# Starting the first row recurrence earlier, and moving the last gate and the second recurrence's opening into the output loop, in a fused transformer kernel

## The chip, the cores and the metric

The kernel runs on one core of one Trainium2 chip. The metric is the device time of one execution in microseconds (us), median of several runs. A core has TensorE (PE: matmuls and transposes), VectorE (DVE), ScalarE (ACT), GpSimd (POOL) and SyncE (SP), which here issues the DMA transfers. Each engine works through its own list of instructions in order; a semaphore wait holds up everything behind it on that engine.

## The reference, cut to what matters

The input x is 8 batches of 512 rows of 512 floats. Four sublayers follow each other: a lightning attention, a feed-forward, a causal softmax attention, and a gated "thought" layer. Each adds a layer norm of its result to x. The part that the change touches is the last sublayer and the attention before it:

```python
x = x + _layernorm(_L1_attn_ref(_layernorm(x, axis=-1), ...), axis=-1)
x = x + _layernorm(_L1_ffn_ref(_layernorm(x, axis=-1), ...), axis=-1)
...
x_norm = layer_norm(x, in_gamma, in_beta)
thought = x_norm[:, -1, :] @ agg_w + agg_b
for _ in range(K_STEPS):                       # K_STEPS = 4
    t = layer_norm(thought, pn_gamma, pn_beta)
    t = jax.nn.gelu(t @ d1_w + d1_b, approximate=False)
    thought = thought + (t @ d2_w + d2_b)
broadcast = (thought @ bc_w + bc_b)[:, None, :]
gate = jax.nn.sigmoid(x @ gate_w + gate_b)
out = x + gate * broadcast
return layer_norm(out, out_gamma, out_beta)
```

The thought of a batch depends only on its last row, so four steps in sequence run on a handful of rows, each step with a 512 x 2048 and a 2048 x 512 product.

## The kernel before

The work is a pipeline over passes n = 0 to 8, each of 48 **slots**. A pass runs the lightning attention of batch n beside the softmax attention of batch n-1. In the last pass only the softmax attention of batch 7 is left: `scores` (PE), mask and maximum (DVE), exponentials (ACT), a causal mask (POOL) and the value products, one or two pieces a slot in slots 5 to 36, then the transposes of its result (slot 39) and the product with `wo1` (slots 41 to 44). The order on every engine is written out by hand: each engine's function runs the same slots.

The thought recurrence is run twice, by `rows_work(run, p)`, which issues on each engine whatever `row_places` puts at position p.

- **Run 0** takes the last rows of batches 0 to 6 together. Its positions are half slots of the last pass (p = 2s and 2s+1). An opening comes first (`stat1`, `stat2`, `norm` on DVE, transposes `T` and the product `agg` on PE, `thought` on DVE), then four steps. In a step DVE does `norm`, PE `T`, DVE `in` (a copy from PSUM), PE `d1a` and `d1b` (halves of the 512 x 2048 product), DVE `bias`, ACT gelu, PE `tr` (transposes), DVE `hid`, PE `d2a` and `d2b`, DVE `part`, PE `sum`, DVE `add`. After the last step come `T`, `in`, the product `bc` and `out` on DVE, which writes `dsc`.
- **Run 1** takes batch 7's row, after the last pass. Its positions belong to the **output loop** over 32 tiles of 128 rows (4 per batch): tile k has positions 2k and 2k+1.

`ROWS_FROM` and `ROWS_PERIOD` are the first position and the distance between steps of the two runs, `ROWS_DVE` and `ROWS_PE` the offsets within a step. The first `d1a` of run 0 waits for all nine weight loads of `row_feed` (four of `d2w`, four of `d1w`, `bcw`), which SP issues at the slots of `FEED_AT`; those of `d1w` wait for the last gate product of batch 6 (PE, slots 1 to 4).

After the last pass PE transposes batch 7's rows (`front_of`), and then forms the four products of batch 7's gate (`gate_product`, 12 matmuls of 512 columns each; bias on DVE by `gate_in`, sigmoid on ACT by `gate`). Run 1's opening stands between these at negative positions. Then three `fin_row` broadcast a batch's thought into PSUM, and the output loop begins. For a tile, DVE multiplies gate by broadcast (L1962, "gated"), PE adds two operands in PSUM (L2427 and L2428, "pair"), DVE, POOL and ACT normalise twice, and SP sends the tile out. Inputs of a batch for the loop come by `fin_load(b)` into a ring of three (`FIN_RING`). Batch 0's are issued in the last slot; those of batches 1 and 2 behind this line on SP's list:

```python
sp.wait_ge(*gate1.need(NB - 1, NT - 1))
for b in range(1, FIN_RING):
    fin_load(b)
```

Of the kernel before, what the change touches and what calls it, by code (L numbers as in the profile page):

```python
# [92 lines left out]
ROWS_FROM, ROWS_PERIOD = (8, -10), (15, 12)  # L93
ROWS_DVE = [dict(norm=0, **{"in": 2}, bias=5, hid=8, part=11, add=13), dict(norm=0, **{"in": 1}, bias=4, hid=6, part=8, add=10)]
ROWS_PE = [dict(T=1, d1a=3, d1b=4, tr=7, d2a=9, d2b=10, sum=12), dict(T=0, d1a=1, d1b=2, tr=5, d2a=6, d2b=7, sum=8)]
# [96 lines left out]
FEED_AT = {**{m: 4 + m for m in range(4)}, **{5 + m: m for m in range(4)}, 9: 8}  # L192
# [113 lines left out]
def build(nc, x, raw_f, raw_i, gate_scale, up_scale, down_scale, rope1_tables, causal, identity_b,  # L306
# [8 lines left out]
    with ExitStack() as ctx:  # L315
# [575 lines left out]
        def _(pool):  # L891
# [92 lines left out]
            for n in range(NB + 1):  # L984
# [45 lines left out]
                for s in range(SLOTS):  # L1030
# [7 lines left out]
                    if c >= 0:  # L1038
                        if s == PREPARE0:
                            layout_low(c, 0)  # L1040
                        for i_ in steps_at(s):
                            if prepare_at(i_) is not None:
                                layout_low(c, prepare_at(i_))
                            if quad2(i_):
                                mask_group(c, i_)
                        if n == NB:
                            for p in (2 * s, 2 * s + 1):
                                rows_work(0, p)
# [19 lines left out]
            for p in sorted(p for p in ROWS_AT[1][3] if p < 0):  # L1068
                rows_work(1, p)
# [28 lines left out]
        def _(act):  # L1098
# [258 lines left out]
            gate(NB - 1)  # L1357

# [20 lines left out]
            for k in range(NF + 2):  # L1379
                if k + 3 < NF:  # L1380
                    fin_first(k + 3)
                if 0 <= k - 2 < NF:
                    fin_last(k - 2)
                if k < NF:

                    for p in (2 * k + 1, 2 * k + 2):
                        rows_work(1, p)
# [3 lines left out]
        def _(dve):  # L1391
# [544 lines left out]
            for m, p in enumerate(sorted(p for p in ROWS_AT[1][0] if p < 0)):  # L1936
                rows_work(1, p)
                if m:
                    gate_in(NB - 1, m - 1, FB[m - 1])

# [10 lines left out]
            for k in range(NF + 2):  # L1951
# [26 lines left out]
                if 0 <= mid < NF:  # L1978
# [3 lines left out]
                        .then_inc(*fin_scaled.hit(mid))  # L1982
                if new < NF:
                    rows_work(1, 2 * new + 1)

        @block.tensor
        def _(pe):
# [418 lines left out]
            ahead = sorted(p for p in ROWS_AT[1][1] if p < 0)  # L2406
            for m in range(NT):
                gate_product(NB - 1, m, FB[m], YnT, gatew)
                if m < 2:
                    rows_work(1, ahead[m])  # L2410

# [9 lines left out]
            for k in range(NF):  # L2421
                if k == NF - NT:
# [122 lines left out]
```

## Time and profile before

| what | value |
|---|---|
| median of 3 runs | 3875.98 us (3874.77 to 3876.49) |
| the profiled execution, its own time | 3875.49 us |
| its span, first to last instruction | 3873.6 us |
| mean granted TensorE clock | 0.972 |
| last pass, VectorE's first mask to its last reciprocal of the softmax | 3463.98 to 3637.45 us |
| output loop, from its first row on VectorE (the first tile's gated product) to the end | 3705.03 to 3873.6 us |

Times within the span count from its start. A row of a timeline gives the start, the duration, the engine, the line of the kernel, the operation with its names, and in brackets how long the engine was idle before it and what ended that.

### The profile page before, as it was taken

How to read it: one execution, taken by the hardware profiler on the slowest of the kernel's cores; microseconds unless marked ns; L12 is line 12 of the kernel's file. 1: busy time of each engine (PE TensorE's matmuls, PEld its weight loads, DVE VectorE, ACT ScalarE, POOL GpSimd, SP SyncE). 2: the span in 40 equal slices, each digit the busy share in tenths (PEclk: the TensorE clock that was granted, in tenths of full speed). 3: DMA queues.
4: the chain of work that ended last, by engine and by line, in shares of the span. 5: the costliest groups of instructions: out<-in, count | busy, mean ns of one | idle time of the engine just before them, and what ended most of it. 6: DMA issues, size and time to landing. Idle time of an engine off the chain costs nothing.

```text
span 3873.6 us, 51710 instructions
## 1 busy us (share of the span) xinstructions
PE 3614.9 (93%) x18752; PEld 2656.7 (69%) x18752; DVE 2558.6 (66%) x4102; ACT 1502.3 (39%) x2327; POOL 1501.3 (39%) x1846
## 2 busy tenths in 40 slices
PE   6878999999999999999999999999999999978787
PEld 5756786687767886687767786687767786654432
DVE  6755677567764776567765776567765777467568
ACT  5523434434242534434243434344243434314323
POOL 3421562246323552245323552255223552231237
PEclk9989999999999999999999999999999999978888
DMA  6567533254324533353335433454325442350232
GB/s 248 182 223 283 193 124 142 101 216 157 131 104 171 188 116 141 127 205 136 133 108 195 164 140 117 152 187 143 139 88 211 142 159 87 120 187 23 77 112 106
DMA packets 173800, 579.03 MB, mean 149 GB/s; under 512 B 14727, under 2 KB 14983, under 8 KB 168174
## 3 DMA queue, kind: packets, MB, share of 16 engines
q1 hardware_dynamic: 169854, 568.38, 40.8%
q10 hardware_dynamic: 3696, 7.34, 0.5%
q8 instruction: 153, 2.51, 0.3%
q14 instruction: 97, 0.79, 0.1%
HBM read 490.21 MB, written 84.93 MB: 148 GB/s over the span
## 4 chain that ended last, share of the span: by engine, by line
PE 59%; DVE 23%; issue 7%; POOL 5%; ACT 3%; DMA 3%; SPq 0%; DVEq 0%; ACTq 0%; POOLq 0%
PE ps_P L2019 21%; PE ps_Y L2019 9%; PE ps_E L2019 6%; PE ps_O L2019 4%; PE ps_O L2256 4%; PE ps_T L2225 3%; PE ps_T L2019 2%; PE ps_E L2239 2%; DVE roped L1451 2%; DVE pf L1513 2%; DVE row_max L1656 2%; DVE ps_T L1649 2%; DVE stats L1417 1%; DVE roped L1445 1%; POOL X L910 1%
## 5 line engine op out<-in xcount | busy, mean ns | idle before, releaser
L2019 PE MATMUL ps_P<-XnT_hi,w_ring 128*128 128x512 f32 x3328 | 1071.4, 403 | 42.3 <-DVE hf L1676 10.7
L2019 PEld LDWEIGHTS ps_P<-XnT_hi,w_ring 128*128 128x128 f32 x3328 | 600.1, 189 | 211.6 <-issue 77.3
L2019 PE MATMUL ps_P<-XnT_lo,w_ring 128*128 128x512 f32 x1664 | 653.6, 393 | 0.0
L1036 POOL TENSOR_TENSOR hT_lo<-hf,hT_hi 128x512 fp32r<-128x512 f32 x128 | 164.8, 1287 | 871.4 <-ACT hT_hi L1100 871.4
L1252 ACT ACTIVATE probs<-ps_E 128x1024 f32<-128x1024 f32 x320 | 328.2, 1026 | 395.3 <-PE ps_E L2239 394.8
L917 POOL TENSOR_TENSOR pT_lo<-pf,pT_hi 128x512 fp32r<-128x512 f32 x256 | 346.4, 1365 | 302.4 <-ACT pT_hi L1100 302.4
L1656 DVE TENSOR_REDUCE row_max<-ps_T 128x2 fp32r<-128x768 f32 (+3 forms) x448 | 399.9, 916 | 11.0
L1649 DVE TENSOR_TENSOR ps_T<-ps_T,mask 128x512 f32<-128x512 f32 (+1 forms) x320 | 188.1, 588 | 301.3 <-PE ps_T L2225 299.5
L2019 PEld LDWEIGHTS ps_P<-XnT_lo,w_ring 128*128 128x128 f32 x1664 | 314.5, 189 | 69.8
L2019 PE MATMUL ps_Y<-w_big,hT_hi 128*128 128x512 f32 x848 | 312.8, 414 | 13.3 <-POOL hT_lo L1036 7.7
L928 POOL TENSOR_TENSOR sines<-swapped,sinT 128x512 f32<-128x512 f32 x160 | 224.8, 1405 | 172.2 <-ACT swapped L1100 166.0
L1100 ACT ACTIVATE pT_hi<-pf 128x512 fp32r<-128x512 f32 x256 | 161.5, 632 | 289.7 <-DVE pf L1513 289.5
L1100 ACT ACTIVATE swapped<-ps_P 64x512 f32<-64x512 f32 x320 | 189.8, 593 | 188.0 <-PE ps_P L2019 106.2
L972 POOL TENSOR_SCALAR_AFFINE_SELECT probs<-probs 128x512 f32<-128x512 f32 x256 | 159.6, 638 | 239.8 <-ACT probs L1252 238.9
L1513 DVE TENSOR_TENSOR pf<-ps_T,dec 128x512 f32<-128x512 f32 x256 | 172.4, 688 | 119.3 <-POOL pT_lo L917 100.6
L2019 PEld LDWEIGHTS ps_Y<-w_big,hT_hi 128*128 128x128 f32 x848 | 159.0, 187 | 81.5 <-issue 16.4
L2225 PE MATMUL ps_T<-KT,QT 64*128 64x256 f32 (+3 forms) x1024 | 164.5, 379 | 42.1 <-DVE row_max L1656 40.5
L2019 PE MATMUL ps_Y<-w_big,oT_hi 128*128 128x512 f32 x512 | 171.9, 397 | 10.7 <-DVE y_acc L1490 6.3
L1666 DVE SCALAR_TENSOR_TENSOR silu<-silu,ps_P 128x512 f32<-128x512 f32 x128 | 87.5, 684 | 141.3 <-ACT silu L1346 141.3
L1445 DVE TENSOR_TENSOR roped<-ps_P,cosT 128x512 f32<-128x512 f32 x160 | 109.7, 685 | 105.0 <-ACT swapped L1100 104.7
L1451 DVE TENSOR_TENSOR roped<-roped,sines 128x512 f32<-128x512 f32 x160 | 158.3, 990 | 24.0 <-POOL sines L928 24.0
L2019 PE MATMUL ps_O<-w_big,oT_hi 128*128 128x512 f32 x512 | 168.9, 391 | 0.0
(319 smaller groups left out, 7401.6 us busy)
## 6 DMA issues: line engine op xcount, KB each, us to landing
w_ring<-split_dram SPq DMA_DIRECT2D x412, 512.0 KB, 3.4
w_big<-split_dram SPq DMA_DIRECT2D x64, 2048.0 KB, 7.6
dec<-decay SPq DMA_DIRECT2D x32, 1024.0 KB, 5.1
split_dram<-w_ring SPq DMA_DIRECT2D x58, 512.0 KB, 4.5
split_dram<-w_big SPq DMA_DIRECT2D x36, 512.0 KB, 4.4
wo1w<-split_dram SPq DMA_DIRECT2D x8, 2048.0 KB, 7.7
gatew<-split_dram SPq DMA_DIRECT2D x7, 2048.0 KB, 11.0
X<-raw_f SPq DMA_DIRECT2D x46, 256.0 KB, 5.1
```

The costliest lines, as they stand in the source:

```text
L917: pool.tensor_tensor(pT[1][:, k % 4, :], pf[:, k % 2, :], pT[0][:, k % 4, :].bitcast(F32), ALU.subtract).then_inc(*p_lo.hit(n, g, k))
L928: pool.tensor_tensor(sines[:, u % 2, :], swapped[:, u % 2, :], sinT[:, :], ALU.mult)\
L972: pool.affine_select(out=corner, in_=corner, compare_op=ALU.is_ge, fill=0.0, base=0, pattern=[[0, 4], [1, P]], channel_multiplier=-1).then ...
L1036: pool.tensor_tensor(hT[1][:, m % IC, :], hf[:, m % 2, :], hT[0][:, m % IC, :].bitcast(F32), ALU.subtract).then_inc(*h_lo.hit(n, m))
L1100: return act.activation(out_, in_, ACT.Copy)
L1252: act.activation(dst[:, heads_of(ns), :].rearrange("p (b n) i -> p b n i", n=len(ns)), psE[:, :, :].rearrange("p b (n i) -> p b n i", n=le ...
L1451: dve.tensor_tensor(roped[:, u % 3, :], roped[:, u % 3, :], sines[:, u % 2, :], ALU.add)\
L1513: dve.tensor_tensor(out_, in_, table, ALU.mult).then_inc(*p_f.hit(n, g, pf_at(g, k)))
L1649: dve.tensor_tensor(corner.rearrange("p b n (k s) -> p b (n k) s", s=P) if nh == 1 else corner, corner.rearrange("p b n (k s) -> p b (n k) ...
L1656: last = dve.reduce_max(row_max[:, g % 2, block, heads_of(ns)].rearrange("p (b n) -> p b n", n=len(ns)), psT[:, :, at:at + len(ns) * w].re ...
L2019: last = pe.matmul(dst, stat[s_], mov[m_], start=first_ and k == 0, stop=last_ and k == n - 1, **kw)
L2225: last = pe.matmul(dst[q][:, at + m * w:at + (m + 1) * w], QT[rows_, g % 3, pair, cols(block)], KT[rows_, g % 3, 0:w], start=True, stop=True)
```

## The change

There are four edits.

1. Run 0 begins at position 4 instead of 8 and its steps are 14 half slots apart instead of 15. Run 1 begins at position 0 of the output loop instead of ten places before it, its steps are 10 positions (5 tiles) apart instead of 12 (6 tiles), and within a step `bias`, `hid`, `part`, `add`, `tr`, `d2a`, `d2b` and `sum` stand one or two positions earlier.
2. `FEED_AT` issues `bcw` in slot 4, ahead of the `d1w` loads of slots 5 to 8, instead of in slot 9 behind them.
3. POOL's share of run 0 is issued between the two pieces of a slot, where it was behind both.
4. The last gate's four products stand in the output loop's first four tiles on PE, into two banks in turn; `gate_in` stands at the end of these tiles on DVE, and `gate` on ACT behind tile 2's last step. Run 1's opening falls into the same tiles (`stat1` at position 0, `T` at 5, `agg` at 7, `thought` at 9; the first step's `norm` at 10). SP's list is as before, so the loads of batches 1 and 2 stand behind a gate product that is now in tile 3.

```diff
--- before.py
+++ after.py
@@ -90,9 +90,9 @@
 
 
 
-ROWS_FROM, ROWS_PERIOD = (8, -10), (15, 12)
-ROWS_DVE = [dict(norm=0, **{"in": 2}, bias=5, hid=8, part=11, add=13), dict(norm=0, **{"in": 1}, bias=4, hid=6, part=8, add=10)]
-ROWS_PE = [dict(T=1, d1a=3, d1b=4, tr=7, d2a=9, d2b=10, sum=12), dict(T=0, d1a=1, d1b=2, tr=5, d2a=6, d2b=7, sum=8)]
+ROWS_FROM, ROWS_PERIOD = (4, 0), (14, 10)
+ROWS_DVE = [dict(norm=0, **{"in": 2}, bias=5, hid=8, part=11, add=13), dict(norm=0, **{"in": 1}, bias=3, hid=5, part=7, add=8)]
+ROWS_PE = [dict(T=1, d1a=3, d1b=4, tr=7, d2a=9, d2b=10, sum=12), dict(T=0, d1a=1, d1b=2, tr=4, d2a=5, d2b=6, sum=7)]
 
 
 def row_places(run):
@@ -189,7 +189,7 @@
 
 LAST_GATE_AT = (1, 2, 3, 4)
 
-FEED_AT = {**{m: 4 + m for m in range(4)}, **{5 + m: m for m in range(4)}, 9: 8}
+FEED_AT = {**{m: 4 + m for m in range(4)}, 4: 8, **{5 + m: m for m in range(4)}}
 
 MEASURE_X, NORM_X = 30, 36
 FRONT_X, HALVES_X, BANKS_X = (42, 43, 44, 45), (44, 44, 45, 46), ("T0", "T1", "P0", "P1")
@@ -1038,14 +1038,15 @@
                     if c >= 0:
                         if s == PREPARE0:
                             layout_low(c, 0)
-                        for i_ in steps_at(s):
-                            if prepare_at(i_) is not None:
-                                layout_low(c, prepare_at(i_))
-                            if quad2(i_):
-                                mask_group(c, i_)
-                        if n == NB:
-                            for p in (2 * s, 2 * s + 1):
-                                rows_work(0, p)
+                        steps = steps_at(s)
+                        for half, these in enumerate((steps[:1], steps[1:])):
+                            for i_ in these:
+                                if prepare_at(i_) is not None:
+                                    layout_low(c, prepare_at(i_))
+                                if quad2(i_):
+                                    mask_group(c, i_)
+                            if n == NB:
+                                rows_work(0, 2 * s + half)
                         t = s - WO1_AT - 1
                         if 0 <= t < NT:
                             rstds("py", c, t)
@@ -1065,8 +1066,7 @@
             pool.wait_ge(fin_shift, 1)
             pool.tensor_tensor(pd_shift[:, :], pd_shift[:, :], minus_one[:, :].to_broadcast([P, NF]), ALU.mult).then_inc(fin_shift, 1)
 
-            for p in sorted(p for p in ROWS_AT[1][3] if p < 0):
-                rows_work(1, p)
+            rows_work(1, 0)
 
             def fin_rstds(k, m, eps_):
                 n = m * 4 + k % 4
@@ -1354,8 +1354,6 @@
                             front_high("xa", n + 1, t, BANKS_X[t], XnT)
             for t in range(NT):
                 front_high("pd", NB - 1, t, FB[t], YnT)
-            gate(NB - 1)
-
             def fin_first(k):
 
                 b, t = divmod(k, NT)
@@ -1381,6 +1379,8 @@
                     fin_first(k + 3)
                 if 0 <= k - 2 < NF:
                     fin_last(k - 2)
+                if k == NT:
+                    gate(NB - 1)
                 if k < NF:
 
                     for p in (2 * k + 1, 2 * k + 2):
@@ -1933,11 +1933,6 @@
                 front_low("pd", NB - 1, t, FB[t], YnT)
                 if t + 2 < NT:
                     norm_xn("pd", NB - 1, t + 2, xr[:, t + 2, :])
-            for m, p in enumerate(sorted(p for p in ROWS_AT[1][0] if p < 0)):
-                rows_work(1, p)
-                if m:
-                    gate_in(NB - 1, m - 1, FB[m - 1])
-
             def fin_measure(k, m, src, need):
                 n = m * 4 + k % 4
                 dve.wait_ge(*need)
@@ -1980,6 +1975,8 @@
                     dve.wait_ge(*fin_moments[0].need(mid))
                     dve.scalar_tensor_tensor(z, ps[SUM_BANKS[mid % 2]][:, :], moments[:, n, 0:1], gam, ALU.subtract, ALU.mult)\
                         .then_inc(*fin_scaled.hit(mid))
+                if new < NT:
+                    gate_in(NB - 1, new, TB[new % 2])
                 if new < NF:
                     rows_work(1, 2 * new + 1)
 
@@ -2403,12 +2400,6 @@
 
             for t in range(NT):
                 front_of("pd", NB - 1, t, FB[t])
-            ahead = sorted(p for p in ROWS_AT[1][1] if p < 0)
-            for m in range(NT):
-                gate_product(NB - 1, m, FB[m], YnT, gatew)
-                if m < 2:
-                    rows_work(1, ahead[m])
-
 
             def fin_row(b):
                 pe.wait_ge(*row_at(row, int(b == NB - 1), "post", 0, 2))
@@ -2419,6 +2410,8 @@
             for b in range(FIN_RING):
                 fin_row(b)
             for k in range(NF):
+                if k < NT:
+                    gate_product(NB - 1, k, TB[k % 2], YnT, gatew)
                 if k == NF - NT:
                     fin_row(NB - 1)
                 pe.wait_ge(*fin_h_done.need(k))
```

The places on TensorE where the move is seen:

At the end of the last pass, before: value products (`probs,V`), the last step of run 0 (from `tr`, L2314), batch 7's transposes (`y`, L2039), then `wo1`.

```order
L2256 MATMUL ps_O<-probs,V 32x256 x4
L2256 MATMUL ps_O<-probs,V 32x128 x4
L2314 MATMUL ps_P<-ident_dec,X 128x128 x4
L2264 MATMUL ps_Y<-ident_dec,yT 128x128 x4
L2319 MATMUL ps_P<-d2w,hiddenT 32x512 x16
L2325 MATMUL ps_P<-X 32x512
L2295 MATMUL ps_P<-ident_dec,thought 128x32 x4
L2039 MATMUL ps_T<-ident_dec,y 128x128 x8
L2039 MATMUL ps_E<-ident_dec,y 128x128 x8
L2300 MATMUL ps_P<-bcw,X 32x512 x4
L2019 MATMUL ps_E<-wo1w,YnT_hi 128x512
```

The same place after, where run 0's d2 halves (`d2w`), `sum` (`X` alone) and `bc` (`bcw`) stand among value products:

```order
L2316 MATMUL ps_P<-d2w,hiddenT 32x512 x8
L2253 MATMUL ps_O<-probs,V 32x512 x4
L2253 MATMUL ps_O<-probs,V 32x384 x4
L2322 MATMUL ps_P<-X 32x512
L2253 MATMUL ps_O<-probs,V 32x256 x4
L2253 MATMUL ps_O<-probs,V 32x128 x4
L2292 MATMUL ps_P<-ident_dec,thought 128x32 x4
L2261 MATMUL ps_Y<-ident_dec,yT 128x128 x4
L2297 MATMUL ps_P<-bcw,X 32x512 x4
L2036 MATMUL ps_T<-ident_dec,y 128x128 x8
L2036 MATMUL ps_E<-ident_dec,y 128x128 x8
L2016 MATMUL ps_E<-wo1w,YnT_hi 128x512
```

The step's products moved from behind the last values transposed back (`yT`) to ahead of it; `bc` stands ahead of the transposes of `y` instead of behind.

At the output loop's start, before: the end of the fourth gate product, three `fin_row` (`dsc`), the first pair, then step 0's `T` and `d1a`.

```order
L2019 MATMUL ps_E<-gatew,YnT_lo 128x512
L2019 MATMUL ps_E<-gatew,YnT_hi 128x512
L2416 MATMUL ps_P<-dsc,ident_dec 128x512
L2416 MATMUL ps_Y<-dsc,ident_dec 128x512
L2416 MATMUL ps_O<-dsc,ident_dec 128x512
L2427 MATMUL ps_E<-fin_h,ident_dec 128x512
L2428 MATMUL ps_E<-fin,ident_dec 128x512
L2295 MATMUL ps_P<-ident_dec,rows 128x32 x4
L2307 MATMUL ps_P<-d1w,X 32x512 x8
```

After, from the end of the fourth gate product, which follows three pairs:

```order
L2016 MATMUL ps_T<-gatew,YnT_lo 128x512
L2016 MATMUL ps_T<-gatew,YnT_hi 128x512
L2420 MATMUL ps_E<-fin_h,ident_dec 128x512
L2421 MATMUL ps_E<-fin,ident_dec 128x512
L2407 MATMUL ps_P<-dsc,ident_dec 128x512
L2297 MATMUL ps_P<-aggw,X 32x512 x4
L2420 MATMUL ps_E<-fin_h,ident_dec 128x512
L2421 MATMUL ps_E<-fin,ident_dec 128x512
L2420 MATMUL ps_E<-fin_h,ident_dec 128x512
L2421 MATMUL ps_E<-fin,ident_dec 128x512
L2292 MATMUL ps_P<-ident_dec,rows 128x32 x4
L2304 MATMUL ps_P<-d1w,X 32x512 x8
```

Step 0's `T` now stands behind pair 5, and the fourth gate product ahead of pair 3.

Within the second step of run 1, before, from the pair behind `d1a` (the second half of it) to `sum`:

```order
L2428 MATMUL ps_E<-fin,ident_dec 128x512
L2416 MATMUL ps_Y<-dsc,ident_dec 128x512
L2307 MATMUL ps_P<-d1w,X 32x512 x8
L2427 MATMUL ps_E<-fin_h,ident_dec 128x512
L2428 MATMUL ps_E<-fin,ident_dec 128x512
L2314 MATMUL ps_P<-ident_dec,X 128x128 x4
L2427 MATMUL ps_E<-fin_h,ident_dec 128x512
L2428 MATMUL ps_E<-fin,ident_dec 128x512
L2319 MATMUL ps_P<-d2w,hiddenT 32x512 x16
L2427 MATMUL ps_E<-fin_h,ident_dec 128x512
L2428 MATMUL ps_E<-fin,ident_dec 128x512
L2325 MATMUL ps_P<-X 32x512
```

After, the same step from the pair behind `d1a` to `sum`:

```order
L2420 MATMUL ps_E<-fin_h,ident_dec 128x512
L2421 MATMUL ps_E<-fin,ident_dec 128x512
L2407 MATMUL ps_O<-dsc,ident_dec 128x512
L2304 MATMUL ps_P<-d1w,X 32x512 x8
L2420 MATMUL ps_E<-fin_h,ident_dec 128x512
L2421 MATMUL ps_E<-fin,ident_dec 128x512
L2311 MATMUL ps_P<-ident_dec,X 128x128 x4
L2316 MATMUL ps_P<-d2w,hiddenT 32x512 x8
L2420 MATMUL ps_E<-fin_h,ident_dec 128x512
L2421 MATMUL ps_E<-fin,ident_dec 128x512
L2316 MATMUL ps_P<-d2w,hiddenT 32x512 x8
L2322 MATMUL ps_P<-X 32x512
```

From `d1a` to `tr` the order is the same (one pair, a `fin_row`, `d1b`, one pair, `tr`). Behind it the pair between `tr` and `d2` has moved between the two halves of `d2`, which were one run of 16, and the pair between `d2` and `sum` has gone behind `sum`.

## Rows read from the trace of the kernel before

**Rows 1.** The page: share of the chain that ended last, by engine
```profile
PE 59%; DVE 23%; issue 7%; POOL 5%; ACT 3%; DMA 3%; SPq 0%; DVEq 0%; ACTq 0%; POOLq 0%
```

**Rows 2.** Chain that ended last, 3640 to 3712: start us, us, what
```profile
3639.78 4.42 PE ps_P L2319 x28
...
3651.51 4.14 PE ps_P L2300 x8
...
3655.64 11.12 PE ps_E L2019 x48
...
3676.93 2.19 PE ps_E L2039 x8
...
3688.26 5.43 PE ps_T L2019 x12
...
3698.28 5.66 PE ps_E L2019 x24
...
3703.94 1.05 PE ps_P L2416 x2
```

**Rows 3.** Timeline, VectorE, end of attention: start, us, what [idle before <-releaser]
```profile
3638.08 0.68 DVE L1775 COPY hiddenT<-ps_P 128x512 f32<-128x512 f32 x1
```

**Rows 4.** Timeline, TensorE, second and fourth group's scores: agg, first d1a
```profile
3479.97 6.30 PE L2300 MATMUL ps_P<-aggw,X 128*32 128x512 f32 x8 [2.09 <-DVE X L1764]
...
3502.88 3.38 PE L2307 MATMUL ps_P<-d1w,X 128*32 128x512 f32 x16
```

**Rows 5.** Timeline, VectorE, same stretch: idle behind agg
```profile
3486.85 0.70 DVE L1649 TENSOR_TENSOR ps_T<-ps_T,mask 128x512 f32<-128x512 f32 x1 [6.93 <-PE ps_T L2225]
```

**Rows 6.** Timeline, SyncE, same stretch: the last of the d1w loads
```profile
3490.65 0.40 SPq L752 DMA_DIRECT2D d1w<-d_w  x1
```

**Rows 7.** DMA, 3488 to 3500: issues, KB each, median us to landing
```profile
d1w<-d_w SPq DMA_DIRECT2D x1, 1024.0 KB, 5.0
```

**Rows 8.** Timeline, SyncE: the second load of batch 1 for the output
```profile
3704.38 0.50 SPq L763 DMA_DIRECT2D fin<-gate_dram  x1
```

**Rows 9.** Timeline, ScalarE: first use of batch 1's loads
```profile
3712.27 0.81 ACT L1366 ACTIVATE fin_h<-fin,pd_shift,pd_rstd 128x512 f32<-128x512 f32 x1 [4.12 <-DMA fin<-gate_dram]
```

**Rows 10.** Windows: us, busy (x) of PE, PEld, DVE, ACT, POOL; clock, DMA, GB/s
```profile
3680.00:3705.00 25.00, 19.80 (x65) 12.80 (x65) 8.77 (x17) 3.23 (x5) 2.16 (x6) 0.86 0.00 0
...
3740.00:3771.00 31.00, 26.63 (x107) 8.95 (x106) 27.09 (x54) 9.82 (x14) 19.75 (x45) 0.89 0.37 134
```

**Rows 11.** Timeline, VectorE: norm of steps 0, 1 and 2, waits between
```profile
3705.64 0.53 DVE L1737 TENSOR_SCALAR rows<-thought,moments,rstd 32x512 f32<-32x512 f32 x1
...
3739.59 1.29 DVE L1737 TENSOR_SCALAR rows<-thought,moments,rstd 32x512 f32<-32x512 f32 x1
...
3752.49 0.69 DVE L1772 TENSOR_TENSOR X<-ps_P,bias 128x512 f32<-128x512 f32 x1 [2.23 <-PE ps_P L2307]
...
3760.94 0.69 DVE L1778 COPY X<-ps_P 128x512 f32<-128x512 f32 x1 [0.51 <-PE ps_P L2319]
...
3770.59 1.29 DVE L1737 TENSOR_SCALAR rows<-thought,moments,rstd 32x512 f32<-32x512 f32 x1
```

**Rows 12.** Timeline, TensorE, the same step: d1a, d1b, d2, a pair's first sum
```profile
3744.03 2.93 PE L2307 MATMUL ps_P<-d1w,X 128*32 128x512 f32 x16 [0.59 <-DVE X L1764]
...
3750.50 1.92 PE L2307 MATMUL ps_P<-d1w,X 128*32 128x512 f32 x16
...
3757.23 3.64 PE L2319 MATMUL ps_P<-d2w,hiddenT 128*32 128x512 f32 x32
...
3760.80 1.13 PE L2427 MATMUL ps_E<-fin_h,ident_dec 128*128 128x512 f32 x2
```

**Rows 13.** Timeline, VectorE: the last rows operation
```profile
3837.68 0.66 DVE L1789 TENSOR_TENSOR rows<-ps_P,y_acc 32x512 f32<-32x512 f32 x1
```

**Rows 14.** Timeline, GpSimd: two tiles' last sums
```profile
3841.34 1.27 POOL L1095 TENSOR_TENSOR fin<-fin 128x512 f32<-128x512 f32 x1
...
3844.66 1.27 POOL L1095 TENSOR_TENSOR fin<-fin 128x512 f32<-128x512 f32 x1
```

## The prediction

> **What bounds the kernel now.** I read the page first: TensorE carries 59% of the chain that ended last, but that is an average over eight passes that the change leaves alone [rows 1]. So I went to the chain of waits from the end of the last attention on, to see what still stands in a line there when the attention has nothing more to give. Then came the timelines of VectorE and TensorE in three places (the last pass's first slots, its end, the output loop), the DMA view where weights arrive, and a table of windows to see which engine is full.
>
> The reader is to see three stretches. At the attention's end VectorE takes `hid` of run 0's last step at 3638.08 [rows 3], when the softmax is done; d2 (4.42 us left of it), sum, transposes, `bc` (4.14) follow in a row, and `wo1` starts only at 3655.64 [rows 2]. That is 17.6 us in which the chain hangs on run 0. Second, between 3680 and 3705 VectorE is busy for 8.77 of 25 us: it waits for the last gate's products, of which one took 5.43 us and the last two 5.66 together [rows 2, 10]. Third, in the loop a step of run 1 takes 31.0 us (3739.59 to 3770.59) [rows 11], and VectorE is busy for 27.09 of 31 us there [rows 10]. It is nearly the bound, but not quite; the rest is waits of 2.23 us at `bias`, 0.51 at `part` [rows 11], and smaller ones. Once the rows are done the tiles follow each other every 3.32 us (3841.34 to 3844.66) [rows 14].
>
> I work with the profiled execution: 3875.49 us, 1.9 more than its span and 0.5 under the median of the three runs. That 0.5 I neglect. A measurement of this kernel can tell about 0.2%, 7.75 us, from no change.
>
> **Run 0, with the weight loads and GpSimd's halves.** Nothing is removed. After the change `d2`, `part`, `sum`, `add`, `T` and `bc` stand among the value products, and what is left between the last division of the softmax and `wo1` is one copy, `bc` and the transposes of y. `bc` takes 4.14 [rows 2], its copy 0.3, and the first transposes about 2: I take 6.3. The line of 17.6 loses 11.3.
>
> Against it stands what the attention now has to hold. The moved products are the same ones that took 4.42 and more on TensorE, about 8 us in the list before `bc`. Beside the softmax TensorE and VectorE wait for each other in turn, so part of it fills gaps: I take 5 us of lengthening. On the other side the opening's statistics, norms and `T` leave the first group for slots 2 to 4, where VectorE waits for gate products: 5 us out of the attention. `agg` held up the second group for 6.93 us of VectorE's time with 6.30 of its own [rows 4, 5]; now a group's maxima stand beside it, worth 2 to 2.5. The transposes in front of the key packing cost 1.1.
>
> The first `d1a` is a wait that the change makes worse. It needs every weight load, and the fourth of `d1w` is issued behind a VectorE cast that feeds SP; it was issued at 3490.65 and needs 5.0 us [rows 6, 7]. Before, `d1a` came at 3502.88 [rows 4], 7 us after the landing. Now it stands about 9 us earlier, behind the scores next to that cast, and waits 2.5 to 3 us; queued behind it on TensorE are the next scores, for which VectorE waits. `bcw` ahead of `d1w` costs nothing there: it is issued in slot 4, while the `d1w` loads still wait for the gate. Adding up: +5 −5 −2.3 +1.1 +3, and about 0.7 for GpSimd's new order: **attention +2.5, after it −11.3, so −8.8.** Bounds: 0, if all of the moved work lengthens the attention; −13, if it all fills gaps and the load is in time.
>
> **The loop's start.** TensorE's list now begins behind the transposes that end at 3679.12 [rows 2]. It holds three `fin_row` (1.05 for the first, 2.8 in all), four gate products (5.66 for two, so 11.3), three pairs at about 2.0 (1.13 for the first sum and as much less the overlap [rows 12]), and `T`, 1.1. The fourth product ends at about 3700.3; before it ended at 3703.94, when `fin_row` begins [rows 2]. SP waits for that product before it issues the loads of batches 1 and 2. The second load of batch 1 went out at 3704.38, behind the first, and its first use came at 3712.27 [rows 8, 9], 8.3 us after the product's end. So batch 1 is there at about 3708.6. Tile 3 ends on VectorE at about 3701, so VectorE stands still for **about 7 us** at tile 4, with every later tile and all of run 1 behind it. Before, this wait had other work beside it.
>
> From there: tile 4 (3.3), `thought` and its statistics (1.5), a wait of 1.2 because GpSimd forms the step's rstd before the tile's, and the first part of tile 5 (2.1) put step 0's norm at about 3716.6; it was at 3705.64 [rows 11]. That is +11, for five tiles that are further along.
>
> The Trainium skill, page "DMA: Bandwidth & Descriptors", section "Anatomy of one DMA — SWDGE (gpsimd) path", gives 2.0 us plus the bytes at 436 GB/s for a transfer issued by GpSimd; for batch 1's two of 1 MB each that would be an estimate of 6.8 us, and the sum would come out 1.5 us lower. These are issued by SyncE and batch 2's are right behind, and the row's 8.3 us decides.
>
> **The steps.** A step before holds six tiles: 31.0 us, of it 3.9 idle, so the rows' own work is 27.1 − 6 × 3.32 = 7.2. After, it holds five: 16.6 + 7.2 = 23.8 and the waits. They grow. TensorE's order between `d1a` and `bias` is unchanged and took 8.46 us (3744.03 to 3752.49) with a `fin_row` of 1.05 in it [rows 2, 11, 12], 7.4 without; VectorE has one tile less to do meanwhile, 3.3 instead of 6.6, so it waits 4.1. `d2` took 3.64 and left 0.51 of wait [rows 11, 12]; now a pair of 2.0 stands in its middle, so `part` waits 2.5. That makes 30.4, hardly less than 31.0. One step has a `fin_row` ahead of `d1b`: 1 more.
>
> Step 0's norm to step 2's took 64.95 (3705.64 to 3770.59); after, 2 × 30.4 + 1 = 61.8. From there to the row's `out` at 3837.68 [rows 13] it took 67.1 for 13 tiles; after, 11 tiles and two steps with 2.8 more of waits: 67.1 − 6.6 + 5.6 = 66.1. `out` falls at 3716.6 + 61.8 + 66.1 = 3844.5, 6.8 later; but one tile more has been done by then (−3.3). **The tail: +3.5.** Bounds: −8, if both waits in the four steps shrink to half and the stall to 5 us or less; +8, if a step's `d1b` and pair run at the pace of the 2.93 of `d1a` [rows 12].
>
> ScalarE's `gate` in the loop is hidden behind VectorE's stall; if that were gone, four activations would stand before tile 5's, some 2.5 us.
>
> **The sum:** 3875.49 − 8.8 + 3.5 = 3870.2; I say 3870.
>
> **The rivals.** *The steps run at VectorE's pace.* `d1a` took 2.93 and `d1b`, the same size, 1.92 [rows 12], with a granted clock of 0.89 over the step [rows 10]. If `d1a` runs at 1.92 and the pair behind it at full pace, `bias` waits 1.9 less: four times, 7.6, and with run 0's gain near 10 the time is 3861. For it: VectorE's list is shorter, so TensorE idles less. Against: TensorE waits for VectorE's norm before each `d1a` as before.
>
> *Run 0's gain is not there.* The softmax's two engines are both in use, the first `d1a`'s wait holds up the scores, and the attention lengthens by 9 us or more. Then only the tail counts: 3877 to 3879, no change. For it: the 2.5 us are a difference of larger terms. Against: 17.6 us at the attention's end are in plain sight, and three quarters of it is order alone.
>
> *Slower: the clock in the first tiles.* In the gap at 3680 to 3705 the granted clock was 0.86 on the mean, and the product that followed a pause took 5.43 instead of 2.83 [rows 2, 10]. If VectorE's share makes TensorE pause between pairs, three of the four products take 2.6 more each and the pairs 1 more each: the fourth product is 11 to 12 us later, the loads and tile 4 with it, and the time is 3882. It decides from a delay of 6 us on, where it eats what the rest gives. Against: VectorE's work in a tile, 3.3 and the gate's bias, is less than a product and a pair, 4.8, so TensorE should hardly pause.
>
> **How the numbers follow.** My forecast, 3870, has 0.42, with a range of its own from 3865 to 3876; steps at VectorE's pace 0.25 (3861); no gain from run 0 0.20 (3878); slow clock 0.13 (3882). Of the forecast's cases some 0.15 lie below 3868.2, where 0.2% begins: with the first rival's 0.25, faster gets 0.40. Slower than 3883.7 are about half of the last rival's cases and a few of the third's: 0.10. The rest, 0.50, is the same. A range from 3859 to 3882 leaves out about 2 in 10.
>
> **What would show it.** Right: `wo1` about 9 us earlier; a first `d1a` with 2 to 3 us before it ended by a DMA; VectorE idle for some 7 us at tile 4, ended by a DMA or by ScalarE's first use of batch 1; norms of run 1 about 30 us apart with waits near 4 and 2.5; `out` 2 us earlier in the span (3844.5 − 8.8). Wrong: a run of idle VectorE at the fourth tile that is absent or twice as long, norms 26 us apart, or an attention that lengthens by more than 6 us.

## The result and the profile after

The changed kernel takes 3903.36 us (median of 4, 3900.66 to 3906.09) against 3875.38 us for the kernel before on the same chip: a ratio of 1.0074, with a 95% interval from 1.0058 to 1.0090. It is slower by 28 us. The forecast was 3870, with 3882 as its upper end.

The page of the kernel after shows the span, and nothing else that stands out against [rows 1]:

```profile
span 3900.9 us, 51711 instructions
...
PE 59%; DVE 22%; issue 8%; POOL 4%; ACT 3%; DMA 3%; SPq 0%; DVEq 0%; ACTq 0%; POOLq 0%
```

So the two traces are read by stretches. The events are the same in both: the last of the four gate biases of batch 6 (VectorE, `y<-ps_E,gate_bias`), the softmax's eighth and last division (`y<-ps_Y,rden`), the first `wo1` matmul, the end of the transposes behind it, and the norms of run 1.

| stretch | before | after | difference | forecast |
|---|---|---|---|---|
| start to last gate bias | 3462.1 | 3465.4 | +3.3 | 0 |
| to the last division | 175.6 | 200.0 | **+24.4** | +2.5 |
| to `wo1` | 17.9 | 7.6 | −10.3 | −11.3 |
| to the end of batch 7's transposes | 23.5 | 23.5 | 0 | 0 |
| to run 1's first norm | 26.5 | 40.9 | **+14.3** | +11 |
| to its fourth norm | 96.5 | 98.5 | +2.0 | −4 |
| to the end | 71.4 | 65.0 | −6.4 | −3 |

(The forecast of the last two lines is its +3.5 for the whole tail less +11, split by its own terms and rounded.) The first line is no effect of the change: up to the first gate bias nothing was edited, and that one stands anywhere between 3453.1 and 3459.8 in the profiles of the kernels below; from the first to the last it is 9.0 us before and after. The second line rests on these rows, the last gate bias and the last division before, and the last gate bias after (the division after is below):

```profile
3462.10 0.69 DVE L1494 TENSOR_TENSOR y<-ps_E,gate_bias 128x512 f32<-128x512 f32 x1 [2.16 <-PE ps_E L2019]
3637.74 0.42 DVE L1636 TENSOR_TENSOR y<-ps_Y,rden 128x256 f32<-128x256 f32 x1
```

```profile
3465.38 0.69 DVE L1494 TENSOR_TENSOR y<-ps_E,gate_bias 128x512 f32<-128x512 f32 x1 [1.06 <-PE ps_E L2016]
```

The part behind the softmax did what was forecast. VectorE after the change, at the place of [rows 3]:

```profile
3665.40 0.42 DVE L1636 TENSOR_TENSOR y<-ps_Y,rden 128x256 f32<-128x256 f32 x1
...
3669.74 0.68 DVE L1789 TENSOR_TENSOR dsc<-ps_P,y_acc 32x512 f32<-32x512 f32 x1 [3.71 <-PE ps_P L2297]
```

`dsc` is done and `wo1` starts at 3672.99, 7.6 us behind the division that ends the attention. The loss is in the attention itself. The first `d1a`, on TensorE:

```profile
3493.50 0.79 PE L2222 MATMUL ps_T<-KT,QT 64*128 64x384 f32 x4 [2.22 <-DVE row_max L1656]
3497.56 3.26 PE L2304 MATMUL ps_P<-d1w,X 128*32 128x512 f32 x16 [3.27 <-DMA d1w<-d_w]
```

It waits 3.27 us for its load, as forecast. Behind it VectorE is idle for 5.95 us, and it does not stop there (VectorE's masks and maxima of the next pieces, and `part`):

```profile
3502.41 0.43 DVE L1649 TENSOR_TENSOR ps_T<-ps_T,mask 128x256 f32<-128x256 f32 x1 [5.95 <-PE ps_T L2222]
...
3522.94 0.43 DVE L1649 TENSOR_TENSOR ps_T<-ps_T,mask 128x256 f32<-128x256 f32 x1 [3.42 <-PE ps_T L2222]
...
3527.75 0.43 DVE L1649 TENSOR_TENSOR ps_T<-ps_T,mask 128x256 f32<-128x256 f32 x1 [3.12 <-PE ps_T L2222]
3528.22 1.23 DVE L1656 TENSOR_REDUCE row_max<-ps_T 128x2 fp32r<-128x1024 f32 x1
3529.36 0.68 DVE L1778 COPY X<-ps_P 128x512 f32<-128x512 f32 x1
```

Here VectorE waits 3.42 and 3.12 us for scores, in the middle of the first step, where no load is awaited. From the last gate bias to the last division VectorE waits 49.6 us for scores; before the change it waited 30.9 (total, times, longest; after and before):

```profile
DVE ps_T L1649 <- PE ps_T L2222: 49.6, 23, 6.0
```

```profile
DVE ps_T L1649 <- PE ps_T L2225: 30.9, 20, 6.9
```

The loop's start, in the chain of the kernel after (start, us, what):

```profile
3696.51 2.00 PE ps_P L2407 x2
3698.51 1.71 PE ps_Y L2407 x2
3700.22 1.71 PE ps_O L2407 x2
3701.93 4.45 PE ps_T L2016 x12
...
3708.09 2.76 PE ps_T L2016 x12
...
3718.05 2.98 PE ps_T L2016 x12
...
3721.46 7.85 DMA fin<-gate_dram
```

The three `fin_row` take 5.4 us and the first gate product 4.45, the former at the lower of TensorE's two clock levels (granted share 0.50 from 3696 to 3702, that is 1.2 GHz) and the latter for most of its time; the other products take 2.8 to 3.0. The loads are issued behind the fourth product and take 7.85. VectorE, at the places of [rows 11] (the lines of the code are five lower):

```profile
3729.41 0.69 DVE L1957 TENSOR_TENSOR fin<-ps_Y,fin 128x512 f32<-128x512 f32 x1 [7.66 <-DMA fin<-gate_dram]
...
3737.37 0.52 DVE L1737 TENSOR_SCALAR rows<-thought,moments,rstd 32x512 f32<-32x512 f32 x1
...
3750.13 0.69 DVE L1772 TENSOR_TENSOR X<-ps_P,bias 128x512 f32<-128x512 f32 x1 [4.10 <-PE ps_P L2304]
...
3761.66 0.69 DVE L1778 COPY X<-ps_P 128x512 f32<-128x512 f32 x1 [2.22 <-PE ps_P L2316]
...
3769.65 1.29 DVE L1737 TENSOR_SCALAR rows<-thought,moments,rstd 32x512 f32<-32x512 f32 x1
```

The wait for batch 1's loads is 7.66 us; the forecast had 7. In this first step `bias` waits 4.10 and `part` 2.22, where 4.1 and 2.5 were forecast.

### The profile page after: what moved, and what is told of

Its sections match the earlier page's. It is cut to its first block, busy times and chain, and to the rows that moved or that the text cites. A ratio compares the mean times of both kernels' runs of the same rounds, so it can differ in the third digit from the quotient of the medians.

```text
span 3900.9 us, 51711 instructions
## 1 busy us (share of the span) xinstructions
PE 3620.6 (93%) x18752; PEld 2657.1 (68%) x18752; DVE 2559.2 (66%) x4102; ACT 1502.5 (39%) x2328; POOL 1501.9 (39%) x1846
## 3 DMA queue, kind: packets, MB, share of 16 engines
q10 hardware_dynamic: 3696, 7.34, 0.5%
## 4 chain that ended last, share of the span: by engine, by line
PE 59%; DVE 22%; issue 8%; POOL 4%; ACT 3%; DMA 3%; SPq 0%; DVEq 0%; ACTq 0%; POOLq 0%
PE ps_P L2016 21%; PE ps_Y L2016 9%; PE ps_E L2016 5%; PE ps_O L2016 4%; PE ps_O L2253 4%; PE ps_T L2016 3%; PE ps_T L2222 3%; PE ps_E L2236 2%; DVE roped L1451 2%; DVE pf L1513 2%; DVE row_max L1656 2%; DVE ps_T L1649 2%; DVE stats L1417 1%; DVE roped L1445 1%; DMA w_big<-split_dram 1%
## 5 line engine op out<-in xcount | busy, mean ns | idle before, releaser
L2016 PE MATMUL ps_P<-XnT_hi,w_ring 128*128 128x512 f32 x3328 | 1072.2, 403 | 39.9 <-DVE hf L1676 10.8
L2253 PE MATMUL ps_O<-probs,V 128*32 128x512 f32 (+3 forms) x2048 | 169.5, 444 | 0.0
```

The source lines that it names most:

```text
L2016: last = pe.matmul(dst, stat[s_], mov[m_], start=first_ and k == 0, stop=last_ and k == n - 1, **kw)
L2253: last = pe.matmul(dst[at:at + 32, j * P:S], V1[:, j, g, :], probs_of(j)[:, m, :], start=(j == 0), stop=(j == NT - 1), skip_group_check=True)
```

## The experiments

Theory A, after the result: the two halves of the change lose separately, run 0 in the attention and run 1 at the loop's start. Its rival B: something smaller, GpSimd's order or the order of the loads, holds up the softmax. Ratios and intervals below are to the kernel before, timed again beside each batch of runs (medians 3875.8, 3876.8 and 3877.2 us). Places within the attention are given in us behind the last gate bias.

**e1: run 0's two numbers back**

```diff
-ROWS_FROM, ROWS_PERIOD = (4, 0), (14, 10)
+ROWS_FROM, ROWS_PERIOD = (8, 0), (15, 10)
```

> The changed kernel with run 0's two numbers back (first position 8, steps 15 half slots apart); weight loads, GpSimd's halves and the whole output loop stay as changed. Theory A: the positions of run 0 lengthened the last attention by 24.4 us, and gave back 10.4 behind it (wo1 starts 207.6 us after the last gate bias instead of 193.5), while the output loop costs 10 us more: this kernel takes about 3886 to 3889 us, with the stretch from the last gate bias to wo1 within 3 us of 193.5. Rival B: it was GpSimd's order or the order of the weight loads that lengthened the attention: about 3900 to 3903, the stretch stays near 207.

Measured: 3889.02 us, ratio to before 1.0033 [1.0022, 1.0045]; from last gate bias to `wo1` 195.2 us, 1.7 more than before. Theory A holds: the output loop costs 13 us, and GpSimd's order and the loads, which stayed changed, lengthen this stretch by 1.7 us at most.

**e2: the changed run 0 alone**

```diff
-ROWS_FROM, ROWS_PERIOD = (8, -10), (15, 12)
+ROWS_FROM, ROWS_PERIOD = (4, -10), (14, 12)
```

(with the changed `FEED_AT` and GpSimd's halves)

> The kernel before with the changed run 0 alone (first position 4, steps of 14, bcw in slot 4, GpSimd's halves); gate and run 1 as before. Theory A: 3875.4 + 14 = about 3889 to 3891 us, the stretch from last gate bias to wo1 near 207. Rival: the two halves of the change meet only in the sum, and run 0 alone would be worth what was forecast (3867): then the output loop alone would carry all of the loss.

Measured: 3889.74 us, 1.0032 [1.0019, 1.0046]; the stretch is 210.4. The two halves add up: 13 and 14 us of the 28.

**e3 and e4: the start or the distance**

```diff
-ROWS_FROM, ROWS_PERIOD = (4, 0), (14, 10)
+ROWS_FROM, ROWS_PERIOD = (8, 0), (14, 10)      # e3
+ROWS_FROM, ROWS_PERIOD = (4, 0), (15, 10)      # e4
```

> The changed kernel with run 0's first position back at 8, steps still 14 apart. If the early start is the cause (the first d1a meets its weight load, 3.3 us of wait and half-speed products behind it, 13.6 us up to the first division of the softmax), most of these 13.6 us come back: 3888 to 3893. If the shorter distance is the cause, the time stays at 3900 to 3906.

> The changed kernel with run 0's steps 15 apart again, first position still 4. If the distance between steps is the cause (the step's products meet the softmax groups in other places), the 10.9 us that were lost between the softmax's fifth and seventh division come back, 3890 to 3894, though the first d1a still waits for its load. If the start is the cause: 3899 to 3905.

Measured: e3 3900.46 us, e4 3915.57. e3 alone would fit the distance as the cause, but e4 refutes it, and both explanations fell: with the old start most of the loss stays, and with the old distance it is 12 us worse. Only the old start and the old distance together are good. What is left of that is their sum, the place at which a step falls. A softmax group is five pieces in three slots, so six half slots; the fifth half slot has the last piece and the sixth none. That gave theory C: what counts is the place of a step in the group, its norm's position modulo 6.

**e5: one whole group earlier**

```diff
-ROWS_FROM, ROWS_PERIOD = (8, -10), (15, 12)
+ROWS_FROM, ROWS_PERIOD = (2, -10), (15, 12)
-FEED_AT = {**{m: 4 + m for m in range(4)}, **{5 + m: m for m in range(4)}, 9: 8}
+FEED_AT = {**{m: (4 + m,) for m in range(4)}, 4: (8, 0), **{4 + m: (m,) for m in range(1, 4)}}
...
-                            row_feed(FEED_AT[s])
+                            for m in FEED_AT[s]:
+                                row_feed(m)
```

> The kernel before with run 0 begun six half slots earlier (first position 2 instead of 8), steps 15 apart as before, and the four d1w loads and bcw issued in slots 4 to 7, ahead of the first group's maxima; gate, run 1 and GpSimd's order as before. Six half slots are one softmax group, so every step meets the groups where it met them before. Theory C (what counts is where in a group a step's products fall): the attention is no longer than before (last division 174 to 180 us after the last gate bias) and the 17.6 us behind it shrink to 7 to 9: about 3866 to 3870. Rival (an early start lengthens the attention in any case): the last division at 188 or later, 3876 to 3885.

Measured: 3873.78 us, 0.9993 [0.9983, 1.0002]. The last division comes at 183.7, between theory and rival; the first five are where they were before (136.0 against 137.3 for the fifth). `wo1` is at 191.9, where it was at 193.5. (In the kernels from position 2 the last gate bias itself comes 10.5 us behind the first, where it was 9.0. Counted from the first, `wo1` comes at 202.4 against 202.5, so up to there nothing is gained, and the 3 us of the whole kernel are not clear of noise.) So it isn't the early start that hurts. But the fourth step, which lay behind the softmax, now lies in it and lengthens it by 8 us, and that takes most of what is gained behind.

**e6: run 1's shorter steps alone**

```diff
-ROWS_FROM, ROWS_PERIOD = (8, -10), (15, 12)
+ROWS_FROM, ROWS_PERIOD = (8, -10), (15, 10)
```

(with the changed offsets of run 1)

> The kernel before with run 1's shorter steps alone: distance 10 instead of 12 and the changed offsets; the opening and the gate stand ahead of the loop as before. Theory: a step takes 31 to 33 us whether five or six tiles lie in it, because bias and part wait for TensorE, so out comes at the same time with four tiles more still to do, at 3.3 us each: about 3885 to 3889. Rival (steps shorten with the tiles, 24 to 27 us): out 15 to 20 us earlier, and the time at 3872 or less.

Measured: 3892.48 us (five runs from 3886.4 to 3894.3), 1.0033 [1.0020, 1.0046]. The norms of the first three steps, on VectorE:

```profile
3710.70 0.53 DVE L1737 TENSOR_SCALAR rows<-thought,moments,rstd 32x512 f32<-32x512 f32 x1
...
3741.96 1.29 DVE L1737 TENSOR_SCALAR rows<-thought,moments,rstd 32x512 f32<-32x512 f32 x1
...
3773.21 1.28 DVE L1737 TENSOR_SCALAR rows<-thought,moments,rstd 32x512 f32<-32x512 f32 x1
```

The first two steps take 31.3 us with five tiles in them, where the second step before took 31.0 with six [rows 11]; the third takes 32.9. `out` comes 132.4 us behind the first norm (132.0 before), and from there to the end it is 49.2 us instead of 35.9: four tiles more are left behind `out`, and that is the loss.

**e7: GpSimd's order back**

```diff
-                            if n == NB:
-                                rows_work(0, 2 * s + half)
+                        if n == NB:
+                            for p in (2 * s, 2 * s + 1):
+                                rows_work(0, p)
```

> The changed kernel with GpSimd's share of run 0 behind both pieces of a slot again, as before. Theory: that edit moves only two short operations a step by one causal mask (0.6 to 1.2 us), worth less than 3 us in all: 3899 to 3907. Rival: this order is what holds up the softmax, 3890 or less.

Measured: 3903.63 us, against 3903.36 for the changed kernel. That edit does nothing that can be measured.

**e8: the d1w loads before the first maxima** (the `FEED_AT` of e5 in the changed kernel)

> The changed kernel with all d1w loads issued in slots 4 to 7, ahead of the first group's maxima, so that the first d1a meets no wait for a DMA. If that wait and the half-speed products behind it are what cost the 13.6 us up to the first division: 3890 to 3895. If the place of the step in the softmax group is the cause, only the wait itself comes back, 3 us at most: 3898 to 3904.

Measured: 3898.72 us; the softmax's first division 3.3 us earlier than in the changed kernel (73.9 against 77.2), the last 1.5 earlier. The first step is 2.8 us shorter (48.1 against 50.9, norm to `add`). The wait for the load is worth about itself and no more.

**e9 and e10: every step at one place of the group**

```diff
-ROWS_FROM, ROWS_PERIOD = (2, -10), (15, 12)
+ROWS_FROM, ROWS_PERIOD = (2, -10), (18, 12)      # e9
+ROWS_FROM, ROWS_PERIOD = (4, -10), (18, 12)      # e10
```

(against e5)

> The kernel before with run 0 from position 2, steps 18 half slots apart (three softmax groups), weight loads early; gate, run 1, GpSimd as before. Every step's norm stands at the same place of a group, position 1 modulo 6, where the kernel before has its first and third step. Theory C (the place in the group decides): the sixth division of the softmax at most 158 us after the last gate bias, as before (152.7) or near it. Rival (the early start or the number of steps inside decides): no difference from the run beside it, beyond 3 us.

> The same, from position 4: every step's norm at position 3 modulo 6, as the changed kernel has its first and fourth step; all else as in the run beside it, two half slots later. Theory C: the softmax is held up in each step, the sixth division 12 us or more later than in the run beside it, and the time 8 us or more longer. Rival: within 3 us of it.

Measured: e9 3867.41 us, 0.9977 [0.9968, 0.9986]; e10 3900.23, 1.0062 [1.0048, 1.0076]. Two half slots' difference in the start is worth 33 us. The sixth division, in e9 (141.9 us behind the last gate bias at 3470.29) and in e10 (170.7 behind 3466.53):

```profile
3612.22 0.42 DVE L1637 TENSOR_TENSOR y<-ps_Y,rden 128x256 f32<-128x256 f32 x1
```

```profile
3637.24 0.42 DVE L1637 TENSOR_TENSOR y<-ps_Y,rden 128x256 f32<-128x256 f32 x1
```

At the last division the difference is 28.7 us (162.4 and 191.1). Behind it e10 loses some more, because `bc` of its last step stands in the midst of the `wo1` products, at 3684.26: from `wo1` to run 1's first norm it takes 58.1 us, and e9 takes 49.4. Theory C holds, and e9 is 9.8 us faster than the kernel before (5 to 12 by its interval). The d1 and d2 halves and `sum` of the second step of e9, on TensorE:

```profile
3541.85 1.92 PE L2308 MATMUL ps_P<-d1w,X 128*32 128x512 f32 x16
3543.70 0.50 PE L2240 MATMUL ps_E<-QT,KT 64*128 64x384 f32 x4
...
3545.16 1.92 PE L2308 MATMUL ps_P<-d1w,X 128*32 128x512 f32 x16
...
3556.98 1.92 PE L2320 MATMUL ps_P<-d2w,hiddenT 128*32 128x512 f32 x16
...
3560.30 1.92 PE L2320 MATMUL ps_P<-d2w,hiddenT 128*32 128x512 f32 x16
...
3566.57 0.62 PE L2326 MATMUL ps_P<-X 128*32 128x512 f32 x1
```

The same in e10:

```profile
3556.66 3.10 PE L2308 MATMUL ps_P<-d1w,X 128*32 128x512 f32 x16
...
3561.58 1.92 PE L2308 MATMUL ps_P<-d1w,X 128*32 128x512 f32 x16
...
3576.85 3.25 PE L2320 MATMUL ps_P<-d2w,hiddenT 128*32 128x512 f32 x16
...
3581.91 1.92 PE L2320 MATMUL ps_P<-d2w,hiddenT 128*32 128x512 f32 x16
3583.65 1.69 PE L2257 MATMUL ps_O<-probs,V 128*32 128x512 f32 x16
...
3589.27 0.62 PE L2326 MATMUL ps_P<-X 128*32 128x512 f32 x1 [2.49 <-DVE X L1779]
```

And VectorE in e10 meanwhile:

```profile
3561.79 0.43 DVE L1650 TENSOR_TENSOR ps_T<-ps_T,mask 128x256 f32<-128x256 f32 x1 [2.89 <-PE ps_T L2226]
...
3566.60 0.43 DVE L1650 TENSOR_TENSOR ps_T<-ps_T,mask 128x256 f32<-128x256 f32 x1 [3.12 <-PE ps_T L2226]
...
3582.12 0.43 DVE L1650 TENSOR_TENSOR ps_T<-ps_T,mask 128x256 f32<-128x256 f32 x1 [2.90 <-PE ps_T L2226]
...
3586.93 0.43 DVE L1650 TENSOR_TENSOR ps_T<-ps_T,mask 128x256 f32<-128x256 f32 x1 [3.12 <-PE ps_T L2226]
...
3588.54 0.68 DVE L1779 COPY X<-ps_P 128x512 f32<-128x512 f32 x1
3593.27 0.70 DVE L1650 TENSOR_TENSOR ps_T<-ps_T,mask 128x512 f32<-128x512 f32 x1 [4.05 <-PE ps_T L2226]
```

In e9 the halves stand behind the scores of a group's first and second piece. There VectorE has, beside mask and maximum, the cast of the maxima and the division of an older group to do, and TensorE's 1.92 us are nearly covered. In e10 they stand behind the third and the fourth piece, each together with the packing transposes or value products of that place, ahead of scores for which VectorE has run dry: 2.89 and 3.12 us for d1, 2.90 and 3.12 for d2. `sum` then waits 2.49 us for `part`, which VectorE takes behind the last piece's maximum (3588.54), and the next group's scores are queued behind `sum`: 4.05. VectorE's wait for scores around this step is 6.7 us in 40 us of e9 and 17.8 in 53 us of e10:

```profile
DVE ps_T L1650 <- PE ps_T L2226: 6.7, 6, 2.4
```

```profile
DVE ps_T L1650 <- PE ps_T L2226: 17.8, 8, 4.1
```

The granted clock differs as well (us, busy of PE, PEld, DVE, ACT, POOL, clock, DMA share, GB/s), here from the last gate bias to the last division of e9 and of e10:

```profile
3470.00:3633.00 163.00, 132.87 (x932) 64.61 (x930) 106.49 (x161) 76.60 (x99) 31.32 (x54) 0.84 0.14 55
```

```profile
3466.00:3658.00 192.00, 146.87 (x917) 73.90 (x919) 107.78 (x162) 77.66 (x100) 31.58 (x54) 0.74 0.11 42
```

It is 0.84 and 0.74 on the mean of the levels of 1.2 and 2.4 GHz; a first half that took 1.92 us in e9 took 3.10 and 3.25 in e10. For about as many matmuls (932 and 917) TensorE is busy for 14.0 us more in e10 and idle for 15.0 us more. Whether the waits brought the clock down, or slower products brought the waits, no run separates.

The steps of six kernels by place (norm's position modulo 6), from the norm to `add`, in us:

| | first step | second | third |
|---|---|---|---|
| before | 37.3 (place 1) | 43.0 (4) | 29.4 (1) |
| after | 50.9 (3) | 44.7 (5) | 38.2 (1) |
| e3 | 36.8 (1) | 51.4 (3) | 38.9 (5) |
| e4 | 52.0 (3) | 47.2 (0) | 44.9 (3) |
| e9 | 37.6 (1) | 36.2 (1) | 29.8 (1) |
| e10 | 47.4 (3) | 49.0 (3) | 38.0 (3) |

In the first step, place 1 takes 37 us in every kernel and place 3 takes 47 to 52; in the second, places 4, 5 and 0 lie between. (The third column also depends on how much of the softmax is left: place 1 takes 29 to 30 where its norm stands at position 49, and 38.2 at 43.) The opening moves along with the start, so the first step of e9 and e10 may differ by more than its place; the second and third, with no opening beside them, differ by 12.8 and 8.2 us. The changed kernel's steps stand at places 3, 5, 1 and 3, and those of e4 at 3, 0, 3 and 0.

**e11: half of the products**

```diff
-                        for c_ in (0, 1) if what == "d1a" else (2, 3):
+                        for c_ in ((0, 1) if what == "d1a" else (2, 3)) if run else ((0,) if what == "d1a" else (3,)):
```

(and the same for `d2a` and `d2b`, in the changed kernel)

> The changed kernel with half of the matmuls of run 0's d1 and d2 products left out (the contraction over half of its rows; the waits and the rest of the chain stay). At 1.9 us a half, four steps lose 15 us of TensorE time. If the length of the products is what holds the softmax up: the last division 10 us or more earlier, 3893 or less. If it is the chain of waits in TensorE's list (T for the norm, sum for part, the transposes for the gelu, with scores queued behind): less than 5 us, 3898 or more.

Measured: 3891.06 us; the last division 11.7 us earlier, at 188.3. So it is the length of the products that holds the softmax up, more than the chain of waits: of the 15 us of TensorE time left out, 11.7 come back, about half of the 24 us. The 3.3 us of wait for the load stay. The same halving at place 1 was not run, so this does not show how much of the 11.7 is owed to the place.

**e12: run 1's steps longer**

```diff
-ROWS_FROM, ROWS_PERIOD = (2, -10), (15, 12)
+ROWS_FROM, ROWS_PERIOD = (2, -10), (15, 13)
```

(against e5)

> The kernel before with run 0 from position 2 and early weight loads, as run before, and run 1's steps 13 positions apart instead of 12. If a step of run 1 takes 31 us by its chain and not by its tiles, half a tile more fits into each of three steps at no time: 5 us less than the kernel before's output loop, 3868 to 3871. Rival: the steps grow by half a tile of VectorE's time each, 1.7 us: no change against that run, 3873 to 3875.

Measured: 3877.26 us, 0.9998 [0.9989, 1.0007], 3.5 us more than e5. Neither expectation fits. The first and third steps are 1.5 and 2.3 us longer than in e5, near the 1.7 of the rival, but the second, which now begins at an odd position, is 4.0 longer and waits more:

```profile
3739.64 0.53 DVE L1738 TENSOR_SCALAR rows<-thought,moments,rstd 32x512 f32<-32x512 f32 x1
...
3754.58 0.69 DVE L1773 TENSOR_TENSOR X<-ps_P,bias 128x512 f32<-128x512 f32 x1 [5.12 <-PE ps_P L2308]
...
3765.12 0.69 DVE L1779 COPY X<-ps_P 128x512 f32<-128x512 f32 x1 [2.49 <-PE ps_P L2320]
...
3776.46 1.29 DVE L1738 TENSOR_SCALAR rows<-thought,moments,rstd 32x512 f32<-32x512 f32 x1
```

That step takes 36.8 us, with 5.12 at `bias` and 2.49 at `part`, like the changed kernel's. So a step's 31 us are no constant either: fewer tiles did not shorten it (e6), but more tiles lengthened it. Which order at the odd position makes it so was not tried.

Issuing the loads of batches 1 and 2 earlier was not tried.

## Why the prediction was wrong

**The step that failed** is the one that put the attention's lengthening at 2.5 us: "Beside the softmax TensorE and VectorE wait for each other in turn, so part of it fills gaps: I take 5 us of lengthening." The attention became 24.4 us longer, and even the bound, which let all of the moved work lengthen it (+11.3), was less than half of that. The prediction's own sign for this, an attention that lengthens by more than 6 us, is what came. The step counted the work that came in and took its place as indifferent. The runs showed that the place is the price: between e9 and e10 each of three steps is 8 to 13 us longer at place 3 than at place 1, and the changed kernel's first step, which was in the attention before as well, takes 13.6 us more at place 3 than it took at place 1 (10.8 more with the load issued in time, e8). The old numbers, 8 and 15, put the steps at places 1 and 4 by turns; 4 and 14 put them at 3, 5, 1 and 3.

Of the 24.4, 11.7 go with half of the products' length (e11), 1.5 to 3.3 with the load (e8), and about 8 are what a fourth step costs in the attention at the places of before (e5); these overlap, so they are not a sum, and how the 24.4 divide between place and work stays open. That last figure answers the 5 us of the forecast: too small by 3, as if none of the 8 us in TensorE's list had filled gaps.

The sum also had the opening too good: with `agg` it was to take 5 and some 2.3 us out of the attention. VectorE's mask of the second group's first piece, behind `agg`, stands 22.1 us behind the last gate bias (3487.47), where it stood 24.8 behind it (3486.85): 2.7 us.

**What was right.** The part behind the softmax: −10.3 against −11.3. The first `d1a`'s wait: 3.27 against 2.5 to 3, and ended by a DMA. GpSimd's order: nothing (e7); `bcw` ahead of `d1w` had no run of its own, and with GpSimd's order it is within the 1.7 us of e1. The stall at tile 4: 7.66 against 7, by loads that took 7.85 us from their issue. The estimate of 6.8 that the prediction worked out from the Trainium skill's formula for transfers issued by GpSimd (page "DMA: Bandwidth & Descriptors", section "Anatomy of one DMA — SWDGE (gpsimd) path") is a microsecond too low for these, which SyncE issues with batch 2's behind them. The waits in the steps: `part` 9.7 us in four, forecast 10; `bias` 17.7, forecast 17.4, but that is in part luck, since the four are 4.10, 6.19, 4.96 and 2.49. That shorter steps don't shorten a step's time: e6.

**What was mis-sized in the tail** is two terms. The loop's start takes 14.3 instead of 11, since the three `fin_row` and the first gate product ran wholly or mostly at the lower clock, 5.4 and 4.45 us instead of 2.8 and 2.83: the mechanism of the rival on the clock, but for one product where it counted three. And the steps took 32.3, 33.0 and 33.3 us instead of 30.4: VectorE's own work was 23.7 to 24.4 us in them, as the sum's 23.8, but it was idle for 7.9 to 9.5 us instead of 6.6. The first step's `d1a` took 3.54 us, its `d1b` 1.92. The tail cost 9.9 us in these profiles, where 3.5 with a bound of 8 was forecast, and `out` stands at 3868.25, 30.6 us later than before instead of 2 earlier.

**The rivals.** Run 0's gain is not there: this came nearest, and it named the right stretch, but its reasons, both engines in use and the load, account for some 11 us of the 24 (8 for the fourth step in e5, 3.3 for the load). Steps at VectorE's pace: refuted by the changed kernel's steps and by e6. The clock in the first tiles: it happened in part.

## What to carry to other kernels

When a chain is woven into a periodic pipeline, its distance has to be read modulo the period of that pipeline: a shorter distance that changes the remainder can cost more than it saves. Look for the place in the group at which the fast engine's long work stands right behind the piece that the slow engine is still busy with, and put every step there; here a distance of three whole groups, longer than before, with an earlier start (e9) beat the kernel before by 9.8 us. Shortening a step in positions gains only if its waits are what the positions space out; where the chain sets its time, fewer tiles beside it are tiles left for later (e6), though more tiles beside it can still lengthen it (e12).

## What was not expected of the hardware

Over the attention, with about as many matmuls, the mean granted clock was 0.84 in e9 and 0.74 in e10: about half of the 29 us between them is TensorE being busy longer, and half is TensorE being idle longer. So the price of a bad place shows twice, though which of the two brings the other is not shown. At the output loop's start, TensorE was idle for 7.20 and 1.01 us around the transposes; the three `fin_row` behind them took 2.00, 1.71 and 1.71 us at a granted clock of 0.50. Before, behind gate products that had kept TensorE busy, they took 2.8 in all, at 1.00.
